# Mixture-of-experts transformer kernel: two token groups of two batches each, and the last two batches' gathers as blocks of 24

## The chip, the cores and the metric

One core of a Trainium2 chip runs the kernel. The metric is device time in microseconds (us) of one execution. Before the change it is 1493.22 us, the median of 3 runs (1492.41 to 1495.59).

## The reference, cut to what matters

Four batches of 512 tokens with 256 features, float32. Every layer is `x = x + f(layernorm(x))`:

```python
x = x + attn0(ln(x))   # 16 query heads of 128, window of 128 keys, rms norm and rope
x = x + moe(ln(x))     # this change
x = x + attn1(ln(x))   # 16 heads of 16, full 512 keys, per batch
x = x + mlp(ln(x))     # 256 -> 1024 -> 256, gelu, ternary weights
# moe, T = 2048 tokens, E = 16 experts, INTER = 176, TOP_K = 6
shared_out = silu_and_mul(xf @ shared_w1.T) @ shared_w2.T          # width 352
probs = softmax(xf @ gate_w.T)
routing_weights, selected = top_k(probs, 6)
gate_up = einsum('th,eoh->teo', xf, w1)
act = silu_and_mul(gate_up)
out = einsum('te,tei,ehi->th', combine, act, w2) + shared_out
```

## The kernel before, in words

A tile is 128 tokens on the 128 partitions; there are NTILES = 16 tiles, 4 to a batch. `x_res` holds the running x. Float32 products are made from high and low parts (three matmuls in place of one), so every operand is split: ScalarE (ACT) writes the high part and VectorE (DVE) or GpSimd (POOL) subtracts it to get the low part. The order of instructions on every engine is written out by hand; engines meet only at semaphores, and each engine works its queue strictly in order.

The expert stage is a loop over 158 units k on all engines. Units 0 to 31 are the shared expert (two halves for each of 16 tiles). Units 32 to 157 are 126 slots: a slot is 128 rows of tokens that chose one expert. Tokens are sorted into slots through memory. `route` (DVE, with one exponential on ACT) turns the router's logits into chosen experts; `count_ranks` (PE) counts how many tokens before this one chose the same expert; `place_tokens` (DVE) turns ranks into row numbers (`index`) and slots into owners. `scatter(g)` (POOL) writes each tile's normed rows six times, once for each chosen expert, with indirect DMAs (line 645) into `xs`; SyncE (SP) loads one slot's rows with `load_rows`, PE turns them (`turn_row`, line 1810), multiplies up (`gate_up`), turns the activation (line 1884) and multiplies down (`down`). ACT copies the result into `y_out` (`keep_y`) and SP stores it to `ys` (`store_y`), eight slots behind the load. `gather` (POOL, line 656) adds six rows for each token back into `x_res`, one indirect DMA for each tile and choice, so 24 for a batch.

The rows are sorted in two groups: group 0 is batch 0 (39 slots), group 1 is batches 1 to 3 (87 slots). A group's first slot can be loaded when all its scatters have landed (`load_rows` waits on `scattered`), and a group's gathers can begin when its last slot has been stored. Batch 0 is routed while shared units 7 to 16 run, batch 3 at units 31 to 40, because row q is turned only two units ahead of its use. `y_out` has two buffers.

Attention 1 works a batch as eight pairs of heads (`pair_step(b, n, ...)`, eight steps i in each; I write the place as (n, i)). Batch b+1 is prepared while batch b runs: PE turns its normed rows at `TURN_AT` and projects queries and keys of tile 0 at `AHEAD_AT` ((6,3) and (7,1) in batch 0, (4,5) and (5,3) later); tile 1 of the batch is projected at (0,5) and (1,3) of its own batch. POOL makes the low parts (`low_part`, `low_tile`, line 707), SP copies the heads to memory and loads them back stacked (`keep_copies` line 495, `stack_pair` line 507), tile 1's for pairs 4 to 7. POOL's loop over batches, between these, also does the bias, the norm (`rstd`, `norm_apply`) and the gathers:

```python
            gather(range(TT, 2 * TT))                      # batch 1, ahead of the loop
            for b in range(BATCHES):
                ... low_tile(b, which, b, 1, which) for b >= 1; rstd; norm_apply; add_bias
                if b + 2 < BATCHES:
                    gather(range((b + 2) * TT, (b + 3) * TT))
                for c in range(KT):
                    low_part(b, 2 + c, [x[:, c, :] for x in xnT], xnT_high, ...)
                if b + 1 < BATCHES:
                    for which in range(2):
                        low_tile(b, 4 + which, b + 1, 0, which)
```

Of the kernel before, what the change touches and what calls it, by code (L numbers as in the profile page):

```python
# [13 lines left out]
F32 = mybir.dt.float32  # L14
# [34 lines left out]
GROUP_OF = (0, 1, 1, 1)  # L49
GROUP_TOKENS = (SEQ, 3 * SEQ)  # L50
# [6 lines left out]
XG_RING = 3  # L57
EARLY = 4
W_RING = 6
LINKS, RANKED = 20, 17  # L60
# [30 lines left out]
def build(nc, dram, out):  # L91
    with ExitStack() as ctx:
# [7 lines left out]
        copies, w_raw = dram["copies"], dram["w_raw"]  # L100
# [56 lines left out]
        y_out = sb("y_out", [P, 2, D], where=part_b)  # L157
        gate = sb("gate", [P, KT, 2, EXPERTS], F32R, part_b)
        lg = sb("lg", [P, TT, EXPERTS], where=part_b)
        gmax = sb("gmax", [P, TT], where=part_b)  # L160
        gsum = sb("gsum", [P, TT], where=part_b)
        ginv = sb("ginv", [P, TT], where=part_b)
        gprob = sb("gprob", [P, TT, EXPERTS + 2], where=part_b)
        gtop = sb("gtop", [P, TT, 8], where=part_b)
        gmark = sb("gmark", [P, TT, EXPERTS + 2], where=part_b)
        chosen = sb("chosen", [P, NTILES, EXPERTS], where=part_b)
        chosen_b = sb("chosen_b", [P, TT, EXPERTS], BF16, part_b)
        rank = sb("rank", [P, NTILES, EXPERTS], where=part_b)
# [5 lines left out]
        ones_e = sb("ones_e", [P, EXPERTS], where=part_b)  # L174
        places = sb("places", [P, NTILES, 8], where=part_b)
# [3 lines left out]
        one_hot = sb("one_hot", [P, SLOTS, EXPERTS], BF16, part_b)  # L179
        steps_e = sb("steps_e", [P, EXPERTS], where=part_b)  # L180
        steps_i = sb("steps_i", [P, PLACES[1]], where=part_b)
        steps_n = sb("steps_n", [P, FILLS[1]], where=part_b)
        tri = sb("tri", [P, 2, P], BF16, part_b)
        w_col = sb("w_col", [P, 4], where=part_b)
        w_pick = sb("w_pick", [P, 4, EXPERTS], where=part_b)
        part_b.close()
# [5 lines left out]
        w_t = [y_out[:, s, :].bitcast(F32R) for s in range(2)]  # L192
# [5 lines left out]
        wqk1_in = sb("wqk1_in", [P, KT * 2 * D], where=part_c)  # L198
        wv1 = [sb(f"wv1_{part}", [P, KT, D], F32R, part_c) for part in ("hi", "lo")]
        wv1_in = sb("wv1_in", [P, KT * D], where=part_c)  # L200
# [51 lines left out]
        y_stored = [sem(f"y_stored{i}") for i in range(2)]  # L252
# [98 lines left out]
        tiles_of = lambda g: range(0, TT) if g == 0 else range(TT, NTILES)  # L351
        rows_in = lambda t: xn[:, t, :] if t < TT else late_rows[:, t - TT, :]
        stores_of = lambda g, s: len([i for i in range(FIRST_SLOT[g] + PLACES[g]) if i % 2 == s])
        LINKS_BEFORE = lambda b: 2 + LINKS * b
# [5 lines left out]
        LOW_BY_DVE = {k: e for k, e in HIGH_AT.items() if e >= 5 and e not in LOW_BY_POOL}  # L360
# [3 lines left out]
        TURN1_AT = LN1_AT + 9  # L364
# [31 lines left out]
        def _(sp):  # L396
# [33 lines left out]

            sp.dma_start(w_raw, dram["wexp"]).then_inc(w_copied, 16)
            for g in range(2):
                sp.dma_start(x_rows[g].rearrange("(p i) f -> p i f", p=P),
                             dram["c_zero"].unsqueeze(1).to_broadcast((P, PLACES[g], ROW))).then_inc(xs_cleared, 16)
# [8 lines left out]
            sp.wait_ge(w_copied, 16)  # L443
# [4 lines left out]
            sp.dma_start(gate_in, dram["gate"]).then_inc(gate_loaded, 16)  # L448
            sp.dma_start(steps_i[:], dram["c_steps"][:, 0:PLACES[1]]).then_inc(steps_loaded, 16)
            sp.dma_start(steps_e[:], dram["c_steps"][:, 0:EXPERTS]).then_inc(steps_loaded, 16)  # L450
            sp.dma_start(steps_n[:], dram["c_steps"][:, PLACES[1]:PLACES[1] + FILLS[1]]).then_inc(steps_loaded, 16)
            for n in range(SHARES + EARLY, SHARES + EXPERTS):
                load_weights(n)
# [13 lines left out]
            def store_y(i):  # L467

                sp.wait_ge(y_kept, i + 1)
                sp.dma_start(y_rows[group_at(i)][rows_at(i), :], y_out[:, i % 2, :]).then_inc(y_stored[i % 2], 16)  # L470

            for j in range(SLOTS + 8):
# [4 lines left out]
                if j == SLOTS - 60:  # L477
                    sp.wait_ge(y_used, SHARED_UNITS)
                    sp.dma_start(wqk1_in[:], dram["wqk1"]).then_inc(wqk1_loaded, 16)
                    sp.dma_start(wv1_in[:], dram["wv1"]).then_inc(wv1_loaded, 16)  # L480
# [54 lines left out]
        def _(pool):  # L535
# [80 lines left out]
            for n in range(LAST_LAG):  # L616
                part_probT(BATCHES, n, False, True)

            def rows_apply(b):

                pool.wait_ge(ln_rstd, b + 1)
                for t in range(TT):
# [4 lines left out]
            def low_weights(n):  # L627
# [6 lines left out]
                nc.gpsimd.tensor_tensor(w[64:P, 2 * HIGH:], w[64:P, 2 * HIGH:].bitcast(F32), w_t[t][64:P, :], ALU.subtract  # L634
# [14 lines left out]
            def gather(tiles):  # L649

                group = GROUP_OF[tiles.start // TT]
                for e in range(TOP_K):
                    for t in tiles:
                        if t >= TT or e >= 1:
                            pool.wait_ge(gathered[t % TT], 16 * (TOP_K * (t // TT) + e))
# [1604 lines left out]
```

## Time and profile before

| what | before |
|---|---|
| median of 3 runs | 1493.22 us |
| profiled execution | 1494.77 us, of which span 1491.8 us |
| PE busy | 1265.1 us (85%) |
| granted clock, mean of the span | 0.925 |
| DVE, ACT, POOL busy | 1060.4, 800.8, 765.0 us |
| attention 0 | up to about 593 us |
| shared units | about 594 to 685 us |
| 126 slots | about 691 to 1014 us |
| attention 1 and MLP | about 1014 to 1492 us |

The busy share of PE is an average over stages. What the change moves lies between about 565 and 1250 us, and there the stretches in which PE stands still are what to look for.

### The profile page before, as it was taken

How to read it: one execution, taken by the hardware profiler on the slowest of the kernel's cores; microseconds unless marked ns; L12 is line 12 of the kernel's file. 1: busy time of each engine (PE TensorE's matmuls, PEld its weight loads, DVE VectorE, ACT ScalarE, POOL GpSimd, SP SyncE). 2: the span in 40 equal slices, each digit the busy share in tenths (PEclk: the TensorE clock that was granted, in tenths of full speed). 3: DMA queues.
4: the chain of work that ended last, by engine and by line, in shares of the span. 5: the costliest groups of instructions: out<-in, count | busy, mean ns of one | idle time of the engine just before them, and what ended most of it. 6: DMA issues, size and time to landing. Idle time of an engine off the chain costs nothing.

```text
span 1491.8 us, 27686 instructions
## 1 busy us (share of the span) xinstructions
PE 1265.1 (85%) x7972; PEld 1015.3 (68%) x7972; DVE 1060.4 (71%) x3060; ACT 800.8 (54%) x2281; POOL 765.0 (51%) x906
## 2 busy tenths in 40 slices
PE   4899999999999998887892999995734818999998
PEld 3689889988998897776781889993312404444477
DVE  6989999999999997785751556762712615788555
ACT  4775565556556556763551556661422515766655
POOL 5766657666765663563674630305584482315221
PEclk9999999999999999999995999997656968999999
DMA  5397800000000003412663874446653463333001
GB/s 182 121 312 217 225 1 2 1 1 1 2 1 2 1 2 125 181 42 89 197 219 108 168 183 125 129 125 146 140 96 71 151 98 93 113 112 105 0 15 43
DMA packets 98642, 147.23 MB, mean 99 GB/s; under 512 B 10212, under 2 KB 76132, under 8 KB 98020
## 3 DMA queue, kind: packets, MB, share of 16 engines
q1 hardware_dynamic: 79316, 117.25, 25.3%
q0 software_dynamic: 19184, 28.23, 9.1%
q8 instruction: 72, 1.18, 0.3%
q14 instruction: 70, 0.57, 0.1%
HBM read 101.04 MB, written 74.37 MB: 118 GB/s over the span
## 4 chain that ended last, share of the span: by engine, by line
PE 42%; POOL 19%; DVE 15%; issue 7%; DMA 4%; ACT 3%; SPq 1%; DVEq 0%; ACTq 0%; POOLq 0%
POOL xs L645 6%; POOL x_res L656 5%; PE ps L2000 4%; PE ps L2039 3%; PE ps L1668 3%; PE ps L1755 3%; PE ps L1670 3%; PE ps L1669 3%; POOL rope L587 2%; PE ps L1711 2%; DVE ssum L945 2%; PE ps L2135 2%; POOL rms L585 2%; PE ps L1842 2%; PE ps L1843 2%
## 5 line engine op out<-in xcount | busy, mean ns | idle before, releaser
L1230 DVE TENSOR_REDUCE nm<-ps 128x1 f32<-128x512 f32 x256 | 166.1, 685 | 165.3 <-PE ps L2000 164.6
L1588 ACT ACTIVATE pT<-ps 128x512 f32<-128x512 f32 x256 | 143.2, 598 | 88.6 <-PE ps L2013 87.1
L656 POOL DMA_INDIRECT x_res<-ys,index x96 | 149.0, 1552 | 54.7 <-issue 26.4
L1040 DVE SCALAR_TENSOR_TENSOR act_in<-ps,w_col,sg 128x176 f32<-128x176 f32 x252 | 72.5, 329 | 127.3 <-ACT sg L1494 126.6
L2000 PE MATMUL ps<-kst,qst 64*128 64x512 f32 x256 | 110.4, 509 | 30.0 <-DMA kst<-copies 28.7
L587 POOL TENSOR_TENSOR rope<-rope 128x384 f32<-128x384 f32 x128 | 132.7, 1036 | 0.0
L1668 PE MATMUL ps<-wqkv_lo,xnT_hi 128*128 128x512 f32 x256 | 126.2, 493 | 7.0 <-DVE wqkv_lo L858 2.7
L1755 PE MATMUL ps<-qkT 128*128 128x128 f32 x896 | 121.6, 276 | 0.0
L2013 PE MATMUL ps<-qsm,kst 64*128 64x512 f32 x256 | 114.8, 505 | 4.9 <-ACT pT L1588 4.4
L2000 PEld LDWEIGHTS ps<-kst,qst 64*128 64x128 f32 x256 | 46.4, 209 | 104.4 <-DVE nm L1230 44.7
L585 POOL TENSOR_TENSOR rms<-msq,minus_half 128x3 f32<-128x3 f32 x128 | 110.4, 863 | 10.0
L583 POOL TENSOR_TENSOR msq<-ssum,eps_sum 128x3 f32<-128x3 f32 x128 | 25.1, 196 | 171.1 <-DVE ssum L945 171.1
L1755 PEld LDWEIGHTS ps<-qkT 128*128 128x128 f32 x896 | 111.0, 193 | 0.6
L1884 PE MATMUL ps<-ident,act_in 128*128 128x128 f32 x316 | 65.0, 288 | 54.6 <-DVE xnT_lo L1047 53.3
L1409 ACT ACTIVATE rope<-ps 128x384 f32<-128x384 f32 x128 | 62.8, 491 | 85.2 <-PE ps L1670 84.7
L1394 ACT ACTIVATE probT<-ps 128x256 f32<-128x256 f32 x128 | 49.2, 385 | 107.0 <-PE ps L1784 80.7
L1442 ACT ACTIVATE yT<-ps,nmax 128x128 f32<-128x128 f32 x256 | 92.6, 375 | 24.4 <-DVE nmax L925 24.3
L1511 ACT ACTIVATE y_out<-ps 128x256 f32<-128x256 f32 x126 | 48.7, 387 | 104.4 <-DMA ys<-y_out 91.5
L909 DVE TENSOR_TENSOR yT<-yT,rsums 128x256 f32<-128x256 f32 x112 | 102.1, 911 | 2.6
L1670 PE MATMUL ps<-wqkv_hi,xnT_hi 128*128 128x512 f32 x256 | 102.8, 402 | 0.0
L1669 PE MATMUL ps<-wqkv_hi,xnT_lo 128*128 128x512 f32 x256 | 102.3, 400 | 0.0
L1711 PE MATMUL ps<-parted,v 128*128 128x256 f32 x384 | 99.2, 381 | 2.0 <-POOL parted L573 1.6
(275 smaller groups left out, 4199.6 us busy)
## 6 DMA issues: line engine op xcount, KB each, us to landing
yT<-xs SPq DMA_DIRECT2D x126, 136.0 KB, 2.3
ys<-y_out SPq DMA_DIRECT2D x126, 128.0 KB
xs<-in_c_zero SPq DMA_DIRECT2D x1, 11832.0 KB, 115.1
w_raw<-in_wexp SPq DMA_DIRECT2D x1, 10944.0 KB, 57.9
wex<-w_raw SPq DMA_DIRECT2D x16, 608.0 KB, 9.0
copies<-qk_hi SPq DMA_DIRECT2D x32, 256.0 KB
qst<-copies SPq DMA_DIRECT2D x32, 256.0 KB, 2.7
kst<-copies SPq DMA_DIRECT2D x32, 256.0 KB, 3.0
```

The lines of the kernel that those rows point to most:

```text
L585: nc.gpsimd.tensor_tensor(rms[:, s, :], msq[:, s, :], minus_half[:, 0:3], ALU.pow).then_inc(rms_ready, 1)
L587: nc.gpsimd.tensor_tensor(rope1[:, s, :], rope1[:, s, :], rope2[:, s, :], ALU.add).then_inc(rotated, 1)
L656: nc.gpsimd.indirect_dma_start(out=x_res[:, t, :], out_offset=None, in_=y_rows[group][:, :], in_offset=bass.IndirectOffsetOnAxis(ap=index[ ...
L1230: V.tensor_reduce(nm1[:, n % 2, t, col:col + 1], ps[:, 1 + s1_slot(p), :], AX.X, ALU.max, negate=True).then_inc(s1_max, 1)
L1588: A(pT1[:, u % 2, 2 * (m % 2) + h, c, :], ps[:, 4 + e % 2, :], ACT.Exp, scale=SCALE1).then_inc(p1_ready, 1)
L1668: MM(out, left[0], right[1], start=first, stop=False, skip_group_check=True)
L1669: MM(out, left[1], right[0], start=False, stop=False, skip_group_check=True)
L1670: return MM(out, left[0], right[0], start=False, stop=last, skip_group_check=True)
L1711: ins = MM(ps[:, 6, 0:2 * P], v0[:, (m if part else m - GROUPS) % V_RING, :], parted[:, r, part].rearrange("p h f -> p (h f)"), start=part ...
L1755: ins = MM(bank[:, h, part, :], qkT[:, m % K_RING, h, :], qkT[:, (m if part else m - GROUPS) % K_RING, 2, :], start=not alone(m) and h == ...
L2000: MM(ps[:, 1 + s1_slot(p), :], qst[rows, n % STACK_RING, t * P:(t + 1) * P], kst[rows, n % STACK_RING, :], start=True, stop=True).then_inc ...
L2013: MM(ps[:, 4 + e % 2, :], kst[rows, m % STACK_RING, c * P:(c + 1) * P], qsm[rows, m % 2, :], start=True, stop=True).then_inc(st_ready, 1)
```

## The change

The two groups become equal: batches 0 and 1, and batches 2 and 3, 63 slots each, so the number of slots stays 126. For this all eight tiles of group 0 are turned and split before unit 0 (into the space of the last two experts' weights, `early_x`, whose load then waits for unit 15), and routing is done once for eight tiles: group 0 at units 0 to 6, group 1 at units 34 to 50. POOL applies the norms of batches 1 and 2 while attention 0 runs out, and takes the low parts of experts 0 to 3. `y_out` has four buffers. Batches 0 and 1 are gathered one after the other during the second group's slots. The gathers of batch 2 stand ahead of the loop over attention 1's batches; those of batch 3 stand at the end of the loop's pass for batch 0, behind its `low_tile`s.

```diff
-GROUP_OF = (0, 1, 1, 1)
-GROUP_TOKENS = (SEQ, 3 * SEQ)
+GROUP_OF = (0, 0, 1, 1)
+GROUP_TOKENS = (2 * SEQ, 2 * SEQ)
+GT = NTILES // 2
-LINKS, RANKED = 20, 17
+LINKS, RANKED = 29, 25
+Y_RING = 4
...
         def row_after(k):
 
-            q = row_of(k + 2) if k + 2 < UNITS else None
-            return q if q is not None and first_unit(q) == k + 2 else None
+            q = row_of(k + 2) if k + 2 < UNITS else 0
+            return q if q >= GT and first_unit(q) == k + 2 else None
+
+        def x_parts(q):
+
+            return [early_x[:, q, part] if q < GT else xT[part][:, q % 2, :] for part in range(2)]
...
-        LN1_AT = UNITS - 30
-        NORM_AT = lambda b: 6 * (b - 1)
-        ROUTE_AT = lambda b: 2 * TT * b + 7
-        HIGH_AT = {0: 2, 1: 3, 2: 4, **{4 + 2 * n: 5 + n for n in range(EXPERTS - 5)}}
-        LOW_BY_POOL = (5, 7, 9, 11)
+        LN1_AT = UNITS - 26
+        ROUTE_AT = ({0: 0, 1: 1, 2: 1, 3: 1, 4: 2, 5: 3, 6: 3, 7: 5, 8: 6},
+                    {0: 34, 1: 36, 2: 38, 3: 40, 4: 42, 5: 44, 6: 46, 7: 48, 8: 50})
+        RANKS_AT = (1, 41)
+        HIGH_AT = {1: 3, **{3 + 2 * n: 4 + n for n in range(EXPERTS - 4)}}
+        LOW_BY_POOL = (0, 1, 2, 3)
+        LOW_AT = {k + 1: e for k, e in HIGH_AT.items() if e not in LOW_BY_POOL}
-        TURN1_AT = LN1_AT + 9
+        TURN1_AT = LN1_AT + 13
...
 (SP)
             for n in range(SHARES + EARLY, SHARES + EXPERTS):
+                if n == SHARES + EXPERTS - 2:
+                    sp.wait_ge(gu_ready, SHARES * GT)
                 load_weights(n)
...
 (POOL)
+            for n in range(LAST_LAG):
+                part_probT(BATCHES, n, False, True)
+                if n == 1:
+                    pool.wait_ge(projected, BATCHES * STEPS)
+                    rstd(1)
+                if 1 <= n <= TT:
+                    rows_apply(1, (n - 1,))
+                if n == 6:
+                    rstd(2)
+                if n >= 6:
+                    rows_apply(2, (n - 6,))
+            low_weights(SHARES)
             rstd(3)
-            rows_apply(3)
+            rows_apply(3, range(TT))
+            for e in LOW_BY_POOL[1:]:
+                low_weights(SHARES + e)
             scatter(0)
             scatter(1)
             pool.wait_ge(y_added, BATCHES * TT)
-            for s in range(2):
+            for s in range(Y_RING):
                 pool.wait_ge(y_stored[s], 16 * stores_of(0, s))
-            gather(tiles_of(0))
+            gather(0)
+            gather(1)
...
-            gather(range(TT, 2 * TT))
+            left = [(b, (n,)) for b in (2, 3) for n in range(TOP_K * TT)]
+
+            def gather_some(count):
+
+                for _ in range(min(count, len(left))):
+                    gather(*left.pop(0))
+
+            gather_some(24)
...
-                if b + 2 < BATCHES:
-                    gather(range((b + 2) * TT, (b + 3) * TT))
                 for c in range(KT):
                     low_part(b, 2 + c, [x[:, c, :] for x in xnT], xnT_high, (i - BATCHES) * KT + c + 1)
                 if b + 1 < BATCHES:
                     for which in range(2):
                         low_tile(b, 4 + which, b + 1, 0, which)
+                    gather_some(24)
...
 (DVE)
             for n in range(LAST_LAG):
                 attention_step(BATCHES, n, False, True, False)
+                if n == 0:
+                    norm_stats(1, 1)
+                if n == 5:
+                    dve.wait_ge(xn_ready, 2 * TT)
+                    norm_stats(2, 2)
...
-            split_row(0)
+            dve.wait_ge(xn_ready, 3 * TT)
+            norm_stats(3, 3)
+            for q in range(GT):
+                split_row(q)
...
 (ACT)
             def keep_y(i):
 
                 act.wait_ge(y_used, SHARED_UNITS + i + 1)
-                if i >= 2:
-                    act.wait_ge(y_stored[i % 2], 16 * (i // 2))
+                if i >= Y_RING:
+                    act.wait_ge(y_stored[i % Y_RING], 16 * (i // Y_RING))
...
 (PE)
-            turn_row(0)
+            for q in range(GT + 1):
+                if q < GT:
+                    turn_row(q)
+                if q >= 1:
+                    logits(q - 1)
             for k in range(UNITS + 2):
...
-                for b in range(BATCHES):
-                    if k == ROUTE_AT(b) + 4:
-                        count_ranks(b)
+                if k in RANKS_AT:
+                    count_ranks(RANKS_AT.index(k))
```

## Rows read from the trace of the kernel before

**Rows 1.** The page: the granted TensorE clock in 40 slices, tenths.

```profile
PEclk9999999999999999999995999997656968999999
```

**Rows 2.** Waits of PE, 560 to 1300 us: total us, times, longest us.

```profile
PE ps L1668 <- POOL xnT_lo L707: 70.6, 2, 35.6
PE ps L1884 <- DVE xnT_lo L1047: 53.3, 28, 29.6
PE ps L2000 <- DMA kst<-copies: 28.7, 3, 15.6
```

**Rows 3.** Timeline of PE: start, us, instruction, idle before and its releaser.

```profile
594.11 0.41 PE L1810 MATMUL ps<-ident,xn 128*128 128x128 f32 x2 [3.15 <-issue]
595.45 0.66 PE L1842 MATMUL ps<-wsh,xnT_hi 128*128 128x352 f32 x1 [0.93 <-DVE xnT_lo L1016]
...
657.48 0.38 PE L1810 MATMUL ps<-ident,late_rows 128*128 128x128 f32 x2
661.84 0.38 PE L1810 MATMUL ps<-ident,late_rows 128*128 128x128 f32 x2
...
691.09 0.69 PE L1810 MATMUL ps<-ident,yT 128*128 128x128 f32 x2 [7.95 <-DMA yT<-xs]
...
782.08 0.38 PE L1810 MATMUL ps<-ident,yT 128*128 128x128 f32 x2
814.15 0.63 PE L1810 MATMUL ps<-ident,yT 128*128 128x128 f32 x2
...
888.58 0.38 PE L1810 MATMUL ps<-ident,yT 128*128 128x128 f32 x2
...
1005.50 0.38 PE L1810 MATMUL ps<-ident,yT 128*128 128x128 f32 x2
```

**Rows 4.** POOL's scatters grouped by tile xs: ns min/median/max, first and last start.

```profile
L645 POOL DMA_INDIRECT xs<-xn,index x24: 957/961/1672, 655.4 to 686.5; - x24
L645 POOL DMA_INDIRECT xs<-late_rows,index x72: 956/960/2132, 713.1 to 807.0; - x72
```

**Rows 5.** Timeline of DVE: first and last instruction of batch 0's routing.

```profile
618.41 0.27 DVE L1063 TENSOR_REDUCE lg<-ps 128x64 f32<-128x128 f32 x1
...
637.63 0.18 DVE L1145 TENSOR_SCALAR index<-places 128x32 int32<-128x32 f32 x1
```

**Rows 6.** POOL's gathers grouped by tile x_res, three stretches, columns as in rows 4.

```profile
L656 POOL DMA_INDIRECT x_res<-ys,index x24: 1534/1542/1646, 827.1 to 869.8; - x24
...
L656 POOL DMA_INDIRECT x_res<-ys,index x24: 1542/1553/1620, 1017.5 to 1067.0; - x24
...
L656 POOL DMA_INDIRECT x_res<-ys,index x24: 1537/1545/1672, 1088.6 to 1131.3; - x24
```

**Rows 7.** Windows: length, busy us of PE, PEld, DVE, ACT, POOL, PEclk, DMA share, GB/s.

```profile
834.00:884.00 50.00, 44.64 (x298) 38.60 (x296) 26.57 (x120) 23.72 (x81) 31.19 (x21) 1.00 0.88 191
884.00:1005.00 121.00, 120.35 (x864) 111.97 (x863) 82.57 (x353) 75.34 (x232) 11.98 (x8) 1.00 0.44 129
```

**Rows 8.** Timeline of PE in attention 1: the stall of batch 0, and (4,0) of batch 1.

```profile
1135.44 0.79 PE L1668 MATMUL ps<-xnT_lo,wqk_hi 128*128 128x512 f32 x1 [35.62 <-POOL xnT_lo L707]
...
1195.04 0.50 PE L2000 MATMUL ps<-kst,qst 64*128 64x512 f32 x1
```

**Rows 9.** Timeline of POOL in attention 1: `low_tile` of batch 1's tile 0, of its tile 1.

```profile
1148.99 1.27 POOL L707 TENSOR_TENSOR qk_lo<-raw,qk_hi 128x512 fp32r<-128x512 f32 x1 [8.10 <-ACT raw L1574]
...
1175.90 1.28 POOL L707 TENSOR_TENSOR qk_lo<-raw,qk_hi 128x512 fp32r<-128x512 f32 x1 [4.50 <-ACT raw L1574]
```

**Rows 10.** Timeline of SP: first load of tile 1's stacks in batch 1.

```profile
1185.49 0.33 SPq L507 DMA_DIRECT2D qst<-copies  x1
```

**Rows 11.** The chain that ended last: start us, us, what.

```profile
1021.34 11.79 DMA copies<-qk_hi
...
1151.52 5.76 DMA copies<-qk_hi
...
1157.66 2.99 DMA kst<-copies
```

More of the change, by code:

```diff
@@ L57 @@
 XG_RING = 3
+KEPT_W = 2 * KT * 3 * D
 EARLY = 4
 W_RING = 6
[L60 removed]
+LINKS, RANKED = 29, 25
+Y_RING = 4
 FILLS = tuple(-(-n // P) for n in GROUP_TOKENS)
@@ L191, in build @@
         aT = [x[:].rearrange("p c f -> p (c f)")[:, 2 * D:4 * D].rearrange("p (s f) -> p s f", s=2) for x in xnT]
-        w_t = [y_out[:, s, :].bitcast(F32R) for s in range(2)]
+        part_y = ExitStack()
+        sb("under_y", [P, KEPT_W], where=part_y)
+        y_out = sb("y_out", [P, Y_RING, D], where=part_y)
+        part_y.close()
+        early_x = wex[:, EXPERTS - 2:EXPERTS, :].rearrange("p n f -> p (n f)")[:, 0:4 * D * GT // 2].rearrange(
+            "p (q a f) -> p q a f", q=GT, a=2)
         xg = yT[:].rearrange("p c f -> p (c f)")[:, 0:XG_RING * ROW].rearrange("p (s f) -> p s f", s=XG_RING)
@@ L615, in _, with rows_apply @@
                     rstd(0)
[L616 to L622, printed above, removed]
+            pool.dma_start(tri[:], dram["c_tri"]).then_inc(tri_loaded, 16)
+            def rows_apply(b, tiles):
+                if 0 in tiles:
+                    pool.wait_ge(ln_rstd, b + 1)
+                for t in tiles:
                     i = b * TT + t
@@ L647, in scatter, with gather @@
                             in_=rows_in(t), in_offset=None).then_inc(scattered[g], 16)
[L649 to L655, printed above, removed]
[L656 to L670 removed]
+            def gather(b, part=range(TOP_K * TT)):
+                for n in part:
+                    e, t = n // TT, b * TT + n % TT
+                    if b >= 1 or e >= 1:
+                        pool.wait_ge(gathered[t % TT], 16 * (TOP_K * b + e))
+                    nc.gpsimd.indirect_dma_start(
+                        out=x_res[:, t, :], out_offset=None, in_=y_rows[GROUP_OF[b]][:, :],
+                        in_offset=bass.IndirectOffsetOnAxis(ap=index[:, t, e:e + 1], axis=0),
+                        compute_op=ALU.add).then_inc(gathered[t % TT], 16)
+            for n in range(LAST_LAG):
[10 more added lines that the diff above has]
+            low_weights(SHARES)
             rstd(3)
[L672 removed]
+            rows_apply(3, range(TT))
+            for e in LOW_BY_POOL[1:]:
+                low_weights(SHARES + e)
             scatter(0)
@@ L1140, in place_tokens @@
                     V.memset(spare[:, 1:2], 0.0)
-                    for t in tiles_of(g):
+                    for t in range(n):
                         ins = V.max(places[:, t, :], spots[:, t, :])
@@ L1144, in place_tokens @@
                     dve.wait_ge(placed, at + 8)
-                    V.tensor_scalar(index[:, tiles, :], places[:, tiles, :], 1.0, None, ALU.subtract).then_inc(index_ready, 1)
+                    V.tensor_scalar(index[:, tiles, :], places[:], 1.0, None, ALU.subtract).then_inc(index_ready, 1)
                 if part == 2:
@@ L1545, in _ @@
             A(gate[:, :, 0, :], gate_in, ACT.Copy).then_inc(gate_high, 1)
-            keep_row(0)
+            for q in range(GT):
+                keep_row(q)
+            high_weights(SHARES + 2)
             for k in range(UNITS + 3):
+                for g in range(2):
+                    if k == ROUTE_AT[g][0]:
+                        act.wait_ge(route_step, LINKS_BEFORE(g) + 3)
+                        A(gexp, lg[:], ACT.Exp).then_inc(gate_exp, 1)
                 if k in HIGH_AT:
@@ L1558, in _ @@
                     keep_row(q)
-                for b in range(BATCHES):
-                    if k == ROUTE_AT(b):
-                        act.wait_ge(route_step, LINKS_BEFORE(b) + 3)
-                        A(gexp, lg[:], ACT.Exp).then_inc(gate_exp, 1)
                 first_heads(k)
```

246 lines of the change are left out of this document (106 added, 140 removed).

## The prediction, written before the change was run

> **What bounds the kernel now.** I read the page first: PE is busy 85% of the span (the table), but the granted clock falls to 5 to 7 tenths in the slices around 700 to 1250 us [rows 1], so somewhere there PE stands still. The waits of PE over 560 to 1300 us say where [rows 2]: 70.6 us in two pieces behind POOL's low part of xnT, 53.3 us of which one piece of 29.6 us in the slots, and 28.7 us for stacked heads. Then the timelines, to see what each piece ends on.
>
> The turned rows of the slots are a clock for the expert stage [rows 3]. Slot 0 is turned at 691.1 after an idle 7.95 us, slot 38 (the last of group 0) at 782.1, slot 39 at 814.2, slot 125 at 1005.5. Between 38 and 39 lie 32.1 us: group 1 can't be loaded until its 72 scatters have been issued, and the last starts at 807.0 [rows 4]. So 39 slots of work (91 us) don't cover 72 scatters that start late. In attention 1 PE stops 35.62 us at (6,3) of batch 0 [rows 8] and the other 35.0 of the 70.6 us at (4,5) of batch 1; each time POOL's 24 gathers (1088.6 to 1131.3 in the first case, rows 6) stand ahead of the low part PE wants. Three stalls, 30 + 35.6 + 35.0 = 101 us beyond the pace, are what the grouping and the gathers' places decide. The rest of the two stages is PE at its pace: between 884 and 1005 us PE is busy 120.35 of 121 us [rows 7].
>
> **The change, part by part.** I make the sum against the profiled execution, 1494.77 us, which has 3.0 us around its span of 1491.8; it stands 1.6 us above the median.
>
> *(a) Up to slot 0.* Before, a scatter begins late because POOL and the routing are late; slot 0 is turned 4.6 us after the last of 24 scatters starts (686.5 to 691.1) [rows 3, 4]. After, slot 0 needs 48 scatters. They come at 1.32 to 1.35 us each (31.1 us over 23 intervals, 93.9 over 71) [rows 4], so slot 0 is turned 47 x 1.33 + 4.6 = 67.1 us after the first scatter. When is that? Attention 0's run-out takes more: DVE gets two batches of statistics in it, POOL eight tiles of norm; I add 3 us (bounds 0 and 6), and a third batch of statistics, 2.2 us by the same work elsewhere, now stands before the first split. Row 0 was turned at 594.1 and used at 595.45 [rows 3], a latency of 1.34 us; with two banks and the logits between, I take 0.8 us a row, so eight rows end near 604. Then the routing. Batch 0's took 19.2 us from first reduction to index with ten units mixed in [rows 5]; now it has twice the tiles but only three units in between. The instructions alone, doubled where they go by tile, are about 12 us; between that and 19.2 I take 15.5, as PE, DVE and ACT wait for each other at unit 1 and one Exp and one Silu table are loaded. First scatter near 619.5, slot 0 near 686.6: **4.5 us earlier** (bounds: 616 gives 8 earlier, 627 gives 3 later). Is anything else later? POOL's own work before it (norm of batch 3, four low parts of weights) should end near 612. The shared units, begun at 604, are held at unit 1 for the ranks until about 613; 30 more at 2.2 us each (two undisturbed ones took 4.36 us, 657.48 to 661.84, rows 3) end near 680, and slot 0's row is wanted two units earlier, so the scatters end last by some 10 us. The loads of the last two experts wait for unit 15, near 642, and are wanted at unit 23: nothing.
>
> *(b) The slots.* 1005.5 - 691.1 = 314.4 us before, for 125 steps. The free pace is (1005.5 - 888.58) / 55 = 2.126 us [rows 3], 265.8 us for 125. Added to it: the routing of batch 3 in the first slots, the traffic of scatters, the traffic of gathers, and the 30 us stall. The stall goes: scatter(1) can begin near slot 14 (index at unit 46), about 720 us, and needs 48 x 1.33 = 64 us, to 784; 63 slots last to about 825. If that cover of 41 us were gone, each us more would be a us of stall. Routing eight tiles in the slots: I take 7 us (5 to 10), as before it was four tiles in adjacent units. Gathers: while 24 of them ran (827 to 870) the DMA share was 0.88 against 0.44 [rows 6, 7], PE lost 5.4 us of busy time in a window of 50. 48 gathers last 89 us; at the same rate that is 11 us, and four buffers of y_out may take much of it, so 0 to 15; I take 6. Scatter traffic 2. Sum 265.8 + 7 + 6 + 2 = 280.8: **33.6 us less** (bounds 22 and 44).
>
> In POOL's queue, behind gather(0) and gather(1) stand the low parts of the first heads and batch 0's norm, which PE wants at unit 145 (slot 113). Gathers begin about 4 us after slot 67 is turned (8 slots of lag of the stores); with 89 for the gathers, 4.5 for the low parts and 6 for the norm POOL is done 103 us after slot 67's row, PE is there (row 115) after 48 x 2.13 to 2.3 = 102 to 110 us. Hidden, by little; each us that is missing is a us of stall at unit 145.
>
> *(c) Attention 1.* The block ahead of the loop stays, with batch 2 in it for batch 1; its 51 us end before `rstd` is wanted, as before. The block for batch 2 in the pass of batch 0 is gone from ahead of `low_part`: **35.6 us less**, and PE keeps its full clock (a 512-column matmul behind the stall takes 0.79 us [rows 8]); I count 3 us for that, 0 to 5. The block in the pass of batch 1 is gone too: **35.0 us less**. In their place comes batch 3's block, behind `low_tile` of batch 1's tile 0, that is from G = 1149.0 + 1.3 = 1150.3 on the old clock [rows 9]. Queued behind it: `low_tile` of tile 1 (two of 1.28 us), then `rstd`, the norm of batch 2, bias, low parts. SP waits for those low tiles to copy tile 1's heads, and PE's pair 4 for the copies. Before, from the last low tile's end (1177.2) to the load's issue (1185.5) [rows 9, 10] and its landing (3.0 more with the second issue 0.4) [rows 11] are 11.7 us. After: G + 44.5 (24 gathers at 1.857, rows 6) + 2.6 + 11.7 = G + 58.8. PE was at (4,0) at 1195.0 [rows 8], G + 44.8. So PE stalls **14.0 us** there, part of it already at (3,6) for the norm. With the slow block (1017.5 to 1067.0, 51.6 us, rows 6) it is 21. I take 15. Nothing lets it be negative: before, pair 4's stacks had 6.5 us of slack at most. Net 35.6 + 3 + 35.0 - 15 = **58.6 us less** (bounds 48 and 62).
>
> The start of that block coincides with the copies of batch 1's tile 0. Rows first: the same copies landed in 5.76 us with POOL quiet and in 11.79 us beside the first block [rows 11]. The Trainium skill, DMA: Bandwidth & Descriptors, section "Issuing engines are not separate DMA queues", says that DMAs run on the same 16 engines and interleave whichever engine began them; by that rule the trace agrees, and batch 1 would start some 6 us later. In my sum it costs nothing, since G + 58.8 is set by POOL and the later start (G + 16.4) still reaches (4,0) at G + 51.
>
> Sum: 4.5 + 33.6 + 58.6 = 96.7; 1494.8 - 96.7 = 1398 for the profiled execution, **1396** beside the median.
>
> **Rivals.** *R1, the traffic and the block cost more.* The gathers beside the slots cost 15 us in place of 6, and batch 3's block goes at the slow rate and its stall (21 us) is followed by a second one, because bias and low parts for (4,5) come late (before, that place stood 35 us behind a block); with the front 3 us later than before: 96.7 - 9 - 6 - 8 - 7 = 67, so 1426. For it: DMA share 0.88 beside gathers [rows 7]. Against: from (4,0) to (4,5) PE has 5.4 us of work and POOL is at those low parts by then.
>
> *R2, the four buffers work better.* PE's 53.3 us at line 1884 are 28 pieces [rows 2]; without the stall of 29.6, 23.7 us are left in small ones. If they are waits for the two y_out buffers, traced back through ACT's order, most go: 12 us beyond my sum, and the front is 4 us faster: 1380. Against: the pace of 2.126 leaves PE 0.65 us idle in 121 [rows 7], so it only helps in the disturbed slots.
>
> *R3, no change.* The stalls move rather than go: batch 3's block would have to hold (4,0) for 111 us. That needs a block of 141 us; the longest was 51.6. *R4, slower.* The one mechanism is the same block in POOL's queue ahead of tile 1's low tiles: above 4.0 + 1.857 = 5.9 us for one gather (44.5 + 97 = 141.5 us for the 24) it decides against the change. Every gather waits for the one before of the same tile, and beside copies that cost 8 us in all in the first block. A gather of 5.9 us isn't in the trace.
>
> *R5, the routing at the front is exposed.* Eight rows and eight tiles' routing stand before PE's third unit; before, routing and weights made the shared units 2.8 us each on the whole (594.1 to 683.1, where the wait for slot 0 begins, rows 3). If that holds for the 30 left from 613 on they end at 697, slot 0's row is turned two units earlier at 691.5, and they end last, not the scatters: 5 us less gain, 1401. It lies within the forecast's range.
>
> **How the numbers follow.** Forecast with R5: 0.62, its own range 1382 to 1412. R1 0.20, R2 0.14, R3 0.02, R4 0.02. The range reaches to R2's and R1's times: 1374 to 1426. A measurement of this kernel tells 0.2% (3 us) from no change: faster 0.96, same 0.01 (of R3, the rest of which is still slightly faster or slower), slower 0.03.
>
> **What would show it.** Right: no idle piece above 10 us at line 1810 or 1884 between slots 62 and 63; slot 0 turned near 687, slot 125 near 967; no 35 us wait at line 1668; a new wait of PE of 10 to 21 us in all in batch 1 at line 1932 (POOL xn) and line 2000 (kst<-copies); 48 gathers in one run beside the slots. Wrong: a first scatter after 627; a wait of PE at unit 145 for POOL's norm; a slot time above 2.3 us beside the gathers; a second stall at (4,5).

## The result, and the profile after

The changed kernel takes 1400.01 us (median of 4 runs, 1398.83 to 1401.54), the kernel before 1493.49 us on the same chip (4 runs, 1492.41 to 1495.59): a ratio of 0.9373, with a 95% interval of 0.9357 to 0.9389. That is 93.5 us less. The forecast was 1396 with a range of 1374 to 1426, so the total came 4 us above it. Of the three terms one went the wrong way, one gave 8 us more than I had written, and one 3 us less.

The span falls from 1491.8 to 1399.0 us, the granted clock rises from 0.925 to 0.947 of full speed. This is the clock line of the page, to be held against [rows 1]. The low slice of the stall between the groups (5, from 783 us) is full now, and the six slices below 9 in attention 1 have become four. A slice is 35 us here. The lowest are the 18th (6, from 595 us, where the rows are turned), the 29th to 31st (6, 6, 7, from 979 us, where attention 1 begins) and the 33rd (7, from 1119 us, in batch 1):

```profile
PEclk9999999999999999969899999999667979999999
```

The waits of PE over the same 560 to 1300 us, to be held against [rows 2]. The 35 us waits for POOL's low part are gone, and so is the 29.6 us piece at the old line 1884 (now 1899). New are the waits for POOL's norm (line 1947); the waits for stacked heads (line 2018) have grown from 28.7 to 37.5 us:

```profile
PE ps L2018 <- DMA kst<-copies: 37.5, 4, 14.5
PE ps L1947 <- POOL xn L721: 12.1, 2, 8.3
PE ps L1827 <- DMA yT<-xs: 11.2, 1, 11.2
...
PE ps L1899 <- DVE xnT_lo L1077: 9.1, 13, 2.0
```

The timeline of PE gives the milestones that [rows 3] gave: the first rows turned at line 1827, slot 0, slots 62 and 63, slots 69 and 111 (around the first and the last of the 48 gathers), and slot 125. Between slots 62 and 63 lie 2.06 us, where slots 38 and 39 lay 32.1 us apart before.

```profile
594.87 1.08 PE L1827 MATMUL ps<-ident,xn 128*128 128x128 f32 x4 [2.72 <-issue]
...
695.59 0.69 PE L1827 MATMUL ps<-ident,yT 128*128 128x128 f32 x2 [11.22 <-DMA yT<-xs]
...
834.24 0.38 PE L1827 MATMUL ps<-ident,yT 128*128 128x128 f32 x2
...
836.30 0.38 PE L1827 MATMUL ps<-ident,yT 128*128 128x128 f32 x2
...
848.73 0.38 PE L1827 MATMUL ps<-ident,yT 128*128 128x128 f32 x2
...
937.55 0.38 PE L1827 MATMUL ps<-ident,yT 128*128 128x128 f32 x2
...
968.30 0.38 PE L1827 MATMUL ps<-ident,yT 128*128 128x128 f32 x2
```

From these lines the three stretches, each held against the prediction:

| stretch | before | predicted | after | difference to before |
|---|---|---|---|---|
| (a) start to slot 0 turned | 691.1 | 686.6 | 695.6 | +4.5 (predicted -4.5) |
| (b) slot 0 to slot 125 | 314.4 | 280.8 | 272.7 | -41.7 (predicted -33.6) |
| (c) slot 125 to the end of the span | 486.3 | 427.7 | 430.7 | -55.6 (predicted -58.6) |

The three differences add up to 92.8 us, which is the difference of the spans.

POOL's scatters grouped by tile (to be held against [rows 4]), and its gathers grouped in three stretches (against [rows 6]). The gathers of batches 0 and 1 are one run of 48 beside the slots:

```profile
L662 POOL DMA_INDIRECT xs<-late_rows,index x72: 956/961/1834, 659.0 to 795.9; - x72
L662 POOL DMA_INDIRECT xs<-xn,index x24: 956/962/1897, 624.3 to 656.8; - x24
...
L672 POOL DMA_INDIRECT x_res<-ys,index x48: 1534/1543/1649, 848.5 to 935.5; - x48
...
L672 POOL DMA_INDIRECT x_res<-ys,index x24: 1544/1554/1640, 980.4 to 1029.3; - x24
...
L672 POOL DMA_INDIRECT x_res<-ys,index x24: 1535/1546/1655, 1072.8 to 1116.3; - x24
```

In attention 1, the places where PE stands still, from its timeline (against [rows 8]). The first pair of batch 0 (999.44), the norm of batch 1, the first pair of batch 1 (1086.21), then in batch 1 the norm of batch 2 and (4,0):

```profile
999.44 5.99 PE L2018 MATMUL ps<-kst,qst 64*128 64x512 f32 x10 [14.47 <-DMA kst<-copies]
...
1047.23 1.09 PE L1947 MATMUL ps<-ident,xn 128*128 128x128 f32 x4 [3.82 <-POOL xn L721]
...
1086.21 0.79 PE L2018 MATMUL ps<-kst,qst 64*128 64x512 f32 x1 [10.72 <-DMA kst<-copies]
...
1126.50 1.09 PE L1947 MATMUL ps<-ident,xn 128*128 128x128 f32 x4 [8.30 <-POOL xn L721]
...
1136.17 0.79 PE L2018 MATMUL ps<-kst,qst 64*128 64x512 f32 x1 [6.00 <-DMA kst<-copies]
```

And POOL's queue around the last block, from its timeline (against [rows 9]). It shows what stands ahead of the block and what waits behind it, the `low_tile` of tile 1, `rstd` and the norm:

```profile
1071.39 1.26 POOL L728 TENSOR_TENSOR qk_lo<-raw,qk_hi 128x512 fp32r<-128x512 f32 x1 [5.50 <-ACT raw L1592]
1072.82 1.66 POOL L672 DMA_INDIRECT x_res<-ys,index  x1 [0.17 <-issue]
...
1116.26 1.55 POOL L672 DMA_INDIRECT x_res<-ys,index  x1 [0.30 <-issue]
1117.25 3.08 POOL L728 TENSOR_TENSOR qk_lo<-raw,qk_hi 128x512 fp32r<-128x512 f32 x2
1119.71 1.62 POOL L563 TENSOR_TENSOR ln_rs<-ln_ve,minus_half 128x4 f32<-128x4 f32 x1
1121.51 4.85 POOL L721 TENSOR_SCALAR xn<-x_res,bn_mv,ln_rs 128x256 f32<-128x256 f32 x4 [0.18 <-POOL ln_rs L563]
```

### The profile page after: what moved, and what is told of

Same layout as the page of the kernel before. It is cut to its first block, busy times and chain, and to the rows that moved or that the text cites. A ratio compares the mean times of both kernels' runs of the same rounds, so it can differ in the third digit from the quotient of the medians.

```text
span 1399.0 us, 27615 instructions
## 1 busy us (share of the span) xinstructions
PE 1260.9 (90%) x7958; PEld 1013.6 (72%) x7958; DVE 1056.9 (76%) x3034; ACT 801.4 (57%) x2273; POOL 768.9 (55%) x906
## 4 chain that ended last, share of the span: by engine, by line
PE 44%; POOL 19%; DVE 15%; issue 7%; DMA 3%; ACT 3%; SPq 1%; DVEq 0%; POOLq 0%; ACTq 0%
POOL x_res L672 7%; PE ps L2018 4%; PE ps L2057 4%; POOL xs L662 4%; PE ps L1686 3%; PE ps L1773 3%; PE ps L1688 3%; PE ps L1687 3%; POOL rope L604 2%; PE ps L1729 2%; PE ps L2153 2%; DVE ssum L972 2%; POOL rms L602 2%; DVE qkn L961 2%; PE ps L2176 2%
## 5 line engine op out<-in xcount | busy, mean ns | idle before, releaser
L2018 PE MATMUL ps<-kst,qst 64*128 64x512 f32 x256 | 109.0, 501 | 39.1 <-DMA kst<-copies 37.5
L662 POOL DMA_INDIRECT xs<-late_rows,index x72 | 72.5, 1007 | 65.7 <-DVE index L1167 44.1
L1513 ACT ACTIVATE sg<-ps 128x176 f32<-128x176 f32 x158 | 50.3, 318 | 93.6 <-PE ps L1861 93.2
```

What stands on the lines that cost most here:

```text
L662: nc.gpsimd.indirect_dma_start(out=x_rows[g][:, :], out_offset=bass.IndirectOffsetOnAxis(ap=index[:, t, e:e + 1], axis=0), in_=rows_in(t), ...
L2018: MM(ps[:, 1 + s1_slot(p), :], qst[rows, n % STACK_RING, t * P:(t + 1) * P], kst[rows, n % STACK_RING, :], start=True, stop=True).then_inc ...
```

## The experiments

Every kernel below is the changed kernel with the edit shown. Ratios are against the kernel before on the same chip; the changed kernel itself stands at 0.9373. "After" is the changed kernel. No run here takes the equal groups alone: that they end the stall between the groups is read from the traces before and after. The slots of the four runs below that leave them as in after took 270.6, 272.9, 273.0 and 273.3 us against its 272.7, so a difference of 3 us there is little more than the spread.

### The ring of `y_out` back at two buffers

```diff
-Y_RING = 4
+Y_RING = 2
```

> The changed kernel with two buffers of y_out in place of four, nothing else. Changed kernel: 1400 us; its slots take 272.7 us from the turn of slot 0 to the turn of slot 125, before they took 314.4 with a stall of 30. Theory 1 (the ring carries the part of the slots' gain beyond the stall: 314.4 - 272.7 - 30 = 11.7 us): 1410 to 1415, and the slots at 283 to 288, ACT waits again for stores of ys. Theory 2 (the stores were waited for but never late for PE): 1398 to 1403, slots at 272 to 275 although ACT waits.

The space of the four buffers stays reserved, so nothing else moves. Measured: 1412.24 us (1409.19 to 1413.96), ratio 0.9458 (0.9441 to 0.9475), so 12 us of the gain go with the two buffers. The slots last from 694.62 to 981.25, 286.6 us in place of 272.7 (13.9 more). The profiled execution, 1409.19 us, is the shortest of the four; ahead of the slots it has 1.0 us less than after and behind them 4.5 less, which this edit doesn't explain. Beside the 48 gathers 42 slots take 98.2 us (slots 70 to 112, 855.74 to 953.90), 2.34 each; in after 88.8 us (slots 69 to 111, 848.73 to 937.55), 2.115 each. The waits of ACT between 840 and 990 us name the resource, ring of two first, then after. Columns: total us, times, longest.

```profile
ACT y_out L1527 <- DMA ys<-y_out: 49.5, 41, 3.7
```

```profile
ACT sg L1513 <- PE ps L1861: 35.1, 62, 0.6
ACT y_out L1527 <- PE ps L1924: 11.8, 55, 1.6
```

With two buffers ACT stands 41 times waiting for a store of `y_out`, and with four never. So the traffic of the gathers doesn't slow PE's operands; it delays the stores, and ACT, which holds PE, waited for the stores. That is rival R2's mechanism.

### Batch 3's block of 24 back ahead of the low parts

```diff
+                if b == 1:
+                    gather_some(24)
                 for c in range(KT):
                     low_part(b, 2 + c, ...)
                 if b + 1 < BATCHES:
                     for which in range(2):
                         low_tile(b, 4 + which, b + 1, 0, which)
-                    gather_some(24)
```

> The changed kernel with batch 3's block of 24 gathers where it stood before: in the pass of batch 1, after norm, bias and weight load, ahead of the low parts of xnT; the changed kernel has it at the end of the pass of batch 0. Theory 1 (a block costs what PE wants while POOL is in it: about 35 us there, against 14.3 us in two waits of batch 1 (8.3 and 6.0), and perhaps 4 us of clock and of slower copies): 18 to 24 us slower, 1418 to 1424, one wait of 35 us at line 1686 and no waits of 8.3 and 6.0. Theory 2 (DMA traffic beside PE's work, not the place in POOL's queue, makes the cost): within 3 us of 1400.

Measured: 1415.07 us (1413.75 to 1417.33), ratio 0.9470 (0.9452 to 0.9488): 15 us slower than after, under the 18 to 24 us expected. The waits of PE over 960 to 1300 us:

```profile
PE ps L1687 <- POOL xnT_lo L728: 35.0, 1, 35.0
PE ps L2019 <- DMA kst<-copies: 27.5, 3, 14.5
...
PE ps L1948 <- POOL xn L721: 3.7, 1, 3.7
```

The 35 us wait is back, at (4,5) of batch 1, and the two waits at line 1947 and 2018 in batch 1 are gone. Against after: +35.0, the waits for `kst` 10.0 less, those for the norm 8.4 less, sum +16.6; the spans differ by 16.6 (1415.6 to 1399.0). Of the 10.0, 6.0 are the wait at (4,0), and 3.0 the start of batch 1: it now waits 7.7 us (at 1082.47) in place of 10.7. The block stood beside the copies of batch 1's tile 0 in after and doesn't here, so this is what that costs; the kernel before, where the same copies ran beside a quiet POOL, waited 7.59 us. The last us of the 10.0 lies in batch 0.

### Batch 1 gathered in attention 1, not in the slots

```diff
             gather(0)
-            gather(1)
...
-            left = [(b, (n,)) for b in (2, 3) for n in range(TOP_K * TT)]
+            left = [(b, (n,)) for b in (1, 2, 3) for n in range(TOP_K * TT)]
```

The places of the blocks stay and one is added, so each block serves the batch before the one it served, and the last of the gathers come a pass later.

> The changed kernel with batch 1 not gathered in the slots; the three blocks in attention 1 are batch 1 ahead of the loop, batch 2 at the end of pass 0, batch 3 at the end of pass 1, so a block is now wanted one batch sooner, by the statistics at (1,1). Theory 1 (what makes the new place cheap is that its batch is wanted a batch later, which the equal groups pay for): PE stops from about (1,1) of batch 1 until the block ends, about 22 to 26 us in place of 14, and the same again in batch 2; less 3 to 6 us for a slot stage with 24 gathers in place of 48: 1424 to 1436. Theory 2 (the place alone does it, what is gathered does not matter): one more block at 14 us, less 5 in the slots: 1406 to 1412.

Measured: 1428.48 us (1425.04 to 1430.17), ratio 0.9566 (0.9549 to 0.9584), 28 us slower than after, which lies in theory 1's range. The slots gain only 3 us (269.6 in place of 272.7), and in attention 1 PE stands 18.6 us at one place and 22.6 us at another. PE's waits over 960 to 1300 us, then DVE's and ACT's over 980 to 1250 us:

```profile
PE ps L2030 <- ACT pT L1605: 26.3, 9, 22.6
PE ps L2017 <- DVE nm L1248: 18.6, 1, 18.6
```

```profile
DVE spare L1268 <- DMA x_res<-ys,index: 19.2, 1, 19.2
...
ACT raw L1591 <- POOL x_res L737: 22.2, 1, 22.2
```

The two views must be read together. PE's releaser is DVE's `nm`, but DVE itself had stood 19.2 us at the point where it wants the gathered rows for a batch's statistics; and ACT had stood 22.2 us for POOL's `x_res`, which in POOL's queue came behind the gathers. 24 gathers last 44.6 us on POOL; moved out of the slots they cost 28.6 us behind slot 125 (459.3 us in place of 430.7), and in the slots 3.

### The same gathers, in small portions

```diff
-            gather_some(24)
+            gather_some(29)
             for b in range(BATCHES):
...
                 for c in range(KT):
                     low_part(b, 2 + c, ...)
+                    gather_some((2, 4)[c])
                 if b + 1 < BATCHES:
                     for which in range(2):
                         low_tile(b, 4 + which, b + 1, 0, which)
-                    gather_some(24)
+                        gather_some((2, 24)[which])
```

29 gathers stand ahead of the loop, 2 and 4 behind the low parts and 2 and 11 behind the low tiles of batch 0's pass.

> The changed kernel with batch 3's 24 gathers spread over the idle time of POOL: 5 ahead of the loop, and in the pass of batch 0 two and four behind the low parts of xnT, two and eleven behind the low tiles. Nothing else. Theory 1 (the two waits of batch 1, 14.3 us, are the block's end in POOL's queue): both waits go, 1384 to 1389. Theory 2 (the gathers' traffic delays the copies of the heads wherever they stand): the waits for the stacks grow at the start of batch 0 and batch 1 by what the others lose, 1394 to 1402.

Measured: 1382.32 us (1380.51 to 1384.1), ratio 0.9258 (0.9240 to 0.9275): 17.7 us faster than after, a little more than the 11 to 16 us expected, and the fastest kernel here. The waits of PE from 690 to 1260 us, against the lines above:

```profile
PE ps L2019 <- DMA kst<-copies: 31.0, 3, 14.9
...
PE ps L1948 <- POOL xn L721: 3.7, 1, 3.7
```

The two waits of batch 1 (8.3 and 6.0 us) are gone and nothing took their place: the last gather now starts at 1091.4 in place of 1116.3. The start of batch 1 still waits 10.9 us, as gathers still run beside its copies. The waits for `kst` and for the norm are 14.9 us less in all, of a span 20.3 us shorter; the profiled execution is the shortest of its four, and the medians are 17.7 us apart. The other 5 us I put down mostly to the clock, without a run that shows it alone: after the two waits the granted clock of after is at its lower level for 20.5 us (1120.3 to 1140.8), while with the small portions it is at the upper level from 1089 to 1180 us. These are windows of the two, after first, then the small portions; columns: length, busy us of PE, PEld, DVE, ACT, POOL, PEclk, DMA share, GB/s.

```profile
1120.00:1141.00 21.00, 8.50 (x34) 3.41 (x34) 2.77 (x4) 3.75 (x7) 11.68 (x10) 0.51 0.51 175
```

```profile
1089.00:1180.00 91.00, 89.59 (x546) 43.99 (x538) 70.78 (x135) 64.09 (x121) 33.99 (x27) 1.00 0.42 132
```

### DVE's low parts of the expert weights left out

Left out of the computation are the low parts of experts 4 to 15's weights, which DVE subtracts (lines 1004 and 1005) while group 0 is scattered; those weights keep their unsplit value there, and a copy of 16 columns stands in the place of each pair.

```diff
                 dve.wait_ge(w_high, n + 1)
-                V.tensor_tensor(w[:, HIGH:2 * HIGH], ..., w[:, 0:HIGH], ALU.subtract)
-                V.tensor_tensor(w[64:P, 2 * HIGH:], ..., w_t[64:P, n % 2, :], ALU.subtract).then_inc(w_split_d, 1)
+                if n < SHARES:
+                    ...
+                else:
+                    V.tensor_copy(w[64:P, 2 * HIGH:2 * HIGH + 16], ...).then_inc(w_split_d, 1)
```

> The changed kernel with VectorE's low parts of twelve experts' weights left out (two subtractions of 1.15 and 0.42 us for each expert are replaced by one copy of 16 columns; experts 4 to 15 then have no proper low parts). Question: why the 47 steps of the first 48 scatters took 66.6 us (1.42 each) and not 62.5. Twelve of them last 1.25 to 1.90 us in place of 0.96, and each begins just when one of the twelve subtractions on VectorE runs. Theory 1 (the subtraction with two inputs in SBUF holds GpSimd up while it writes a scatter): no scatter above 1.1 us but a few, the 47 steps take 59.5 to 61 us, slot 0 is turned 6 to 8 us earlier, the kernel 5 to 8 us faster, 1392 to 1395. Theory 2 (the scatters are slowed by the DMA traffic of the weights' loads, which stays): 66 us as now, and 1397 to 1401.

Measured: 1395.95 us (1394.42 to 1397.96), ratio 0.9356 (0.9337 to 0.9374), 4 us below after with intervals that overlap, so as a time it is inconclusive, and the trace decides. The 47 steps of the scatters take 61.3 us (623.8 to 685.1), in after 66.6 (624.3 to 690.9), and slot 0 is turned at 689.79, 5.8 us earlier. Its scatters, in groups as above:

```profile
L662 POOL DMA_INDIRECT xs<-xn,index x24: 956/960/1791, 623.8 to 654.7; - x24
L662 POOL DMA_INDIRECT xs<-late_rows,index x24: 956/960/962, 656.0 to 685.1; - x24
```

In the second group the longest takes 0.962 us, when the subtractions are gone; in after the longest takes 1.834. After has twelve scatters of 1.25 to 1.90 us among its first 48. The expectation says that each begins just when one of the twelve subtractions of 128x960 runs; the timelines show that for eleven. The twelfth long one (1.37 us, at 631.98) started while the 128x1008 operation of line 1176 ran, and the subtraction at 635.13 lengthened none: one scatter had started before it, the next 0.09 us before its end. The order counts. Here the scatter at 629.00 had started when the subtraction at 629.70 began, and kept its 0.96 us; the next started while it ran and was lengthened. POOL first, then DVE:

```profile
629.00 0.96 POOL L662 DMA_INDIRECT xs<-xn,index  x1 [0.30 <-issue]
630.27 1.41 POOL L662 DMA_INDIRECT xs<-xn,index  x1 [0.30 <-issue]
```

```profile
629.70 1.15 DVE L1004 TENSOR_TENSOR wex<-wex 128x960 fp32r<-128x960 f32 x1
```

So DVE's subtractions lengthen the scatters by 5.3 us over the 47, net of two scatters that meet DVE's 128x1008 operations more fully here (see the last section). Both figures of theory 1 were missed by little: 61.3 us against 59.5 to 61, and 1396 against 1392 to 1395. Of the 5.8 us at slot 0 about 2 are given back in the slots (274.7 us in place of 272.7), some of it perhaps spread, which I didn't trace, and some 3 us remain in the span (1396.1 to 1399.0).

### The first block held back until the first copies have landed

```diff
+            pool.wait_ge(copies_kept[0], KEPT_COPIES)
             gather_some(24)
             for b in range(BATCHES):
```

> The changed kernel with one wait more: POOL does not begin the block of 24 gathers ahead of the loop before the copies of batch 0's first heads have landed. Question: what the interleaving of gathers and copies on the DMA engines costs. In the changed kernel the six copies are issued from 978.8 on, the gathers from 980.4, the last copy lands in 11.0 us, a copy issued beside a quiet POOL in 5.8, and PE waits 14.5 us for the first stacks and 6.4 us later on. Theory 1 (the gathers slow the copies): the first wait falls from 14.5 to about 9, the second too, 5 to 11 us faster, 1389 to 1395; POOL's block ends some 5 us later and still before the norm of batch 1 is wanted. Theory 2 (the copies are slow by themselves at this place, since they come together with the last stores of the slots and with each other): 1397 to 1403, and a first wait of 14.

Measured: 1396.06 us (1394.61 to 1400.25), ratio 0.9362 (0.9339 to 0.9385). The medians are 4 us apart, the intervals overlap, so as a time it is inconclusive, and it lies between the ranges of both theories; the trace is clearer. The chain that ended last shows the copies beside the block in after, then alone here:

```profile
984.20 11.01 DMA copies<-qk_hi
```

```profile
981.30 6.44 DMA copies<-qk_hi
```

From PE's timeline, the first wait and the one for batch 1's norm:

```profile
991.25 6.00 PE L2019 MATMUL ps<-kst,qst 64*128 64x512 f32 x10 [8.44 <-DMA kst<-copies]
...
1043.30 1.09 PE L1948 MATMUL ps<-ident,xn 128*128 128x128 f32 x4 [7.21 <-POOL xn L721]
```

The first wait falls from 14.47 to 8.44 us. But the block now begins at 988.6 in place of 980.4, its last gather starts 6.2 us later (1035.5 in place of 1029.3), and PE waits 7.21 us in place of 3.82 for batch 1's norm behind it: of 6.0 us won, 3.4 are paid back there. From slot 125 to the end the span is 2.0 us shorter.

### The small portions with that wait

The small portions as above, with the same wait and 27 gathers ahead of the loop in place of 29.

```diff
-            gather_some(29)
+            pool.wait_ge(copies_kept[0], KEPT_COPIES)
+            gather_some(27)
```

> The spread gathers of the run small (1382 us) and the wait of the run wait_copies together, 27 gathers ahead of the loop in place of 29. If both effects are what theory 1 of either run says they add up: 1372 to 1378. If the block's later end now holds the norm of batch 1 back, half of it is lost: 1378 to 1382.

Measured: 1383.9 us (1383.3 to 1384.72), ratio 0.9278 (0.9262 to 0.9293), no better than the small portions alone, and above both ranges that were expected. PE's waits from 690 to 1260 us:

```profile
PE ps L2020 <- DMA kst<-copies: 28.1, 3, 11.4
PE ps L1949 <- POOL xn L721: 11.3, 1, 11.3
```

The waits for stacked heads are 2.9 us shorter than without the wait, the wait for batch 1's norm 7.6 us longer. POOL's block is the tighter chain there: the last gather ahead of the norm starts 4.6 us later (1043.3 in place of 1038.7), PE goes on 4.3 us later (1051.1 in place of 1046.8), and all that the first copies gave is lost in that wait.

## Why the prediction was right or wrong

**Term (a), up to slot 0, failed.** Predicted was 4.5 us earlier, with bounds from 8 earlier to 3 later; measured was 4.5 later. Three sizes were off, 9.0 us in all against slot 0 at 686.6. First, the start of unit 0. The terms as written give 594.1 + 3 + 2.2 + 8 x 0.8 = 605.7 and not 604. The run-out of attention 0, 3 us in the sum, made the first turn 0.8 us later; the statistics of batch 3 held the first split, so that the first logits began at 597.64. And "I take 0.8 us a row" was too little: a row took 1.2 us, eight of them 9.6 us to unit 0 in place of 6.4. Here are two rows from PE's timeline (594 to 607 us), each a turn and four small matmuls of the logits, of which the first is shown; the turns are those of rows 2 and 3:

```profile
598.52 0.69 PE L1827 MATMUL ps<-ident,xn 128*128 128x128 f32 x2
598.86 0.38 PE L1872 MATMUL ps<-gate,wex 128*128 128x32 f32 x1
...
599.71 0.69 PE L1827 MATMUL ps<-ident,xn 128*128 128x128 f32 x2
```

The turns lie 1.19 us apart (1.19 to 1.30 for all), with no idle between in the timeline: it is PE itself, at a granted clock of 0.53 in this window, nearly all of it the lower level of 1.2 GHz, to which it fell at 594.7 us, when PE had stood nearly 2.7 us. I had reckoned the pace as a hand-over between engines, had named the logits but not added up their matmuls, and had left out the clock. Unit 0 began at 607.19 and not 604: 3.2 us. Second, the way from there to the first scatter was 17.1 us and not 15.5; the routing proper, from first reduction to index (607.38 to 623.19), took 15.8, close to what I took. Third, "47 x 1.33": the 47 steps took 66.6 us and not 62.5, mostly by the subtractions beside them. The pace of 1.32 to 1.35 us that I took [rows 4] was an average that held some of this. The undisturbed step is 0.96 + 0.30 = 1.26 us, and the twelve subtractions fall now within 47 steps; the mean was 1.42. What stood up: the 4.6 us from the last scatter to slot 0 (690.9 to 695.6), and that the scatters, not the shared units, end last; PE waits 11.2 us for slot 0's rows. So R5, in which the shared units end last, didn't happen.

**Term (b), the slots, was right in its cause and too small.** The stall between the groups is gone as written (the last of scatter(1) began at 795.9, 40 us before slot 63 was turned). Of what I had added to the free pace of 265.8 us, routing and scatter traffic (9 us) measured 6.4: 69 steps took 153.1 us up to slot 69, at 2.126 that is 146.7. The gathers, 6 in my sum, cost nothing against the free pace: 42 steps in 88.8 us, 89.3 at that pace; and the run with batch 1 gathered later puts 24 of them at 3 us, little more than the spread. The last 14 took 1.0 us more than theirs. The mis-sized part is the gathers, and the cause is the four buffers: with two, the same slots take 13.9 us more. That is R2's mechanism, to which I gave a chance of 0.14. By it the slots would have taken 280.8 - 12 = 268.8 us, 3.9 less than they did, and my own sum lay 8.1 above them. Against it I had said that it only helps in the disturbed slots; but beside routing, scatters and gathers nearly all of them are. Of the 13.9 us of the ring, 5.8 lie ahead of slot 70 and 9.4 in the 42 slots behind it, less 1.3 in the last 13; so the ring also lowered what routing and scatters cost. R2's other half, a front 4 us faster, didn't happen. POOL's norm for unit 145 came in time (941.9), as written.

**Term (c), attention 1, was right to 3 us.** Both waits of 35 us are gone and the new ones came where they were put: 8.3 us for the norm and 6.0 for tile 1's stacks, 14.3 against "I take 15". That it is the block's place in POOL's queue that makes them is shown twice, by putting it elsewhere (the 35 us come back) and by cutting it up (both vanish). The clock's term of 3 us is not shown by itself: PE's waits in attention 1 for the low part, the stacks and the norm fell from 103.0 to 49.6 us (3.7 us before were for the norm), 53.4 of the 55.6, which leaves 2.2 for it and all else. The 3 us that are missing are, for the most part, the start of batch 1: 10.7 us of wait in place of 7.7. I had seen this and written "In my sum it costs nothing", as POOL's chain alone would set (4,0). The argument put POOL's chain at G + 58.8; it was G + 63.5 (G = 1072.65, the end of the low tile), since the copies of tile 1 and the loads behind them were slower too: 10.7 us from the last low tile to the load's issue and 5.7 us to PE, 8.3 and 3.4 in the forecast. So both chains came later, and the step that failed is that the late start of batch 1 would hide behind POOL's chain. The Trainium skill, DMA: Bandwidth & Descriptors, section "Issuing engines are not separate DMA queues", has DMAs of all issuing engines interleave on the same 16 engines; the trace agrees: the first copies took 6.44 us alone and 11.01 beside the block, and where the prediction gave 6 us for batch 1's start by that rule, 3.0 were found. Why tile 1's copies were slow after the block had ended wasn't isolated.

**The rivals.** R1's second stall at (4,5) didn't come: POOL's low part was there in time. R3 and R4 fell: the gathers of batch 3's block came 1.89 us apart (1072.8 to 1116.3 over 23), close to the 1.86 before. The forecast of 1396 came so close by luck, as errors of opposite sign met: +9.0 in (a), -8.1 in (b) and +3.0 in (c) make +3.9, against 4.0 measured.

**What the change leaves on the table.** The block of 24 for batch 3 is a part of the change that a run shows to cost: two equal groups with small portions are 17.7 us faster than with the block.

## What to carry to other kernels

A long run of work on an in-order queue is priced by what stands behind it: 24 gathers of 1.86 us cost about 3 us beside the slots, 14 us ahead of two low tiles and a norm, and 35 us ahead of a low part that PE wants at once. So cut a block until no portion is longer than the slack of what follows. When traffic slows a stage, look first for a buffer ring that couples the slow store to the compute engine; two more buffers hid 48 gathers almost entirely. Price an operation by its undisturbed row and its neighbours apart, not by a mean over a stretch, since the neighbours change when the work is moved.

## What the runs showed of the hardware

A scatter on GpSimd takes 0.96 us with 0.30 between two. It takes longer when it starts while VectorE works at an operation with two large float32 operands from SBUF, a subtraction of 128x960 (1.15 us) or an operation of 128x1008 (1.20 us), and then by about what is left of that operation. With 1.00 us left (scatter at 674.87, subtraction from 674.72) it took 1.83 us, with 0.58 left (630.27) 1.41, with 0.42 left (644.17) 1.26. A scatter that had started first kept its 0.96 us. With the subtractions gone two above 1.2 us are left among the 48, of 1.79 us each, and they too started beside such operations, of 128x1008 elements:

```profile
625.27 1.79 POOL L662 DMA_INDIRECT xs<-xn,index  x1 [0.30 <-issue]
...
628.63 1.79 POOL L662 DMA_INDIRECT xs<-xn,index  x1 [0.30 <-issue]
```

```profile
625.01 1.20 DVE L1172 TENSOR_TENSOR one_hot<-ends,steps_i 128x1008 bf16<-128x1008 f32 x1
...
628.37 1.21 DVE L1179 TENSOR_TENSOR one_hot<-owner_f,steps_e 128x1008 bf16<-128x1008 f32 x1
```

No such effect came from operations that read one of two operands from PSUM, or that have only one: in after, scatters that started with up to 0.41 us left of such a subtraction of 128x256 took 0.96 to 0.98 us, and in the kernel before one that started (716.77) with 0.50 us left of a reduction of 128x1392 took 0.96. The Trainium skill, GPSIMD Engine Reference, section "Key points", says that GpSimd's SBUF interfaces are shared with VectorE and that instructions of VectorE with two SBUF inputs contend for them. The trace agrees, and gives it a size for an indirect DMA: up to 0.94 us beside an instruction of 1.15 us.
